# Attention softmax: the row maximum as the bias of the exponential on ScalarE instead of a subtraction on GpSimd

**Profile.** The page is one execution under the profiler, slowest core; times in us unless marked ns, Lnnn a source line. Parts: engine busy times, 40 slices in busy tenths (PEclk is TensorE's granted clock), DMA queues, the critical chain, the costliest instruction groups (busy, mean ns, idle before and its releaser), DMA issues.

```text
span 3058.3 us, 78240 instructions
## 1 busy us (share of the span) xinstructions
PE 2324.4 (76%) x29954; PEld 1864.8 (61%) x29954; DVE 1819.3 (59%) x6459; ACT 1638.5 (54%) x2465; POOL 1196.5 (39%) x1035
## 2 busy tenths in 40 slices
PE   1677787877788777888777878777877777878784
PEld 0566665666666666666666666666666666666663
DVE  2466556666556666566666557666557665567652
ACT  1555565555555555565555555545556555656552
POOL 3344334334334344344343344343344343344321
PEclk9788899888989888898888989888999888998997
DMA  2323443223443224433224443234432244432231
GB/s 73 80 65 93 98 98 87 55 60 93 98 98 79 56 65 96 98 94 82 54 65 98 98 95 68 59 73 97 99 87 63 53 93 98 98 84 63 60 81 35
DMA packets 243108, 243.76 MB, mean 80 GB/s; under 512 B 154362, under 2 KB 222122, under 8 KB 230314
## 3 DMA queue, kind: packets, MB, share of 16 engines
q1 hardware_dynamic: 236586, 221.70, 30.3%
q0 software_dynamic: 6144, 16.79, 2.5%
HBM read 137.66 MB, written 100.68 MB: 78 GB/s over the span
## 4 chain that ended last, share of the span: by engine, by line
PE 43%; DVE 20%; issue 17%; DMA 8%; ACT 6%; POOL 4%; DVEq 0%; POOLq 0%; SPq 0%; ACTq 0%
PE ps L817 12%; PE ps L829 12%; PE ps L933 6%; DMA orel<-o_dram 6%; DVE rows L671 5%; PE ps L893 4%; PE ps L915 3%; PE ps L836 3%; ACT parts L520 3%; DVE rq L742 3%; DVE xrk L781 3%; POOL rq L497 2%; DVE h L760 2%; DVE mrows L671 2%; DMA o_dram<-xrk 2%
## 5 line engine op out<-in xcount | busy, mean ns | idle before, releaser
L497 POOL TENSOR_TENSOR rq<-rq,mx 128x512 f32<-128x512 f32 x512 | 558.9, 1097 | 767.0 <-DVE mx L742 764.9
L520 ACT ACTIVATE rk<-ps 128x512 f32<-128x512 f32 x1024 | 611.9, 640 | 180.5 <-PE ps L817 99.0
L893 PE MATMUL ps<-ks,qs 96*128 96x128 bf16 x2048 | 522.4, 286 | 78.3 <-DVE rq L729 54.7
L742 DVE CUSTOM_DVE_ANT_0 rq<-ps,rq 128x128 f32<-128x128 f32 x2048 | 467.6, 285 | 145.2 <-PE ps L817 135.0
L817 PE MATMUL ps<-ident,rk 128*128 128x128 f32 x2048 | 532.7, 309 | 0.0
L729 DVE COPY rq<-ps 128x512 f32<-128x512 f32 x288 | 189.0, 685 | 348.7 <-PE ps L879 348.2
L572 ACT ACTIVATE rq<-rq 128x1024 f32<-128x1024 f32 x256 | 274.6, 1073 | 226.7 <-POOL rq L497 226.7
L817 PEld LDWEIGHTS ps<-ident,rk 128*128 128x128 f32 x2048 | 321.4, 157 | 105.2 <-issue 59.6
L893 PEld LDWEIGHTS ps<-ks,qs 96*128 96x128 bf16 x2048 | 244.7, 120 | 143.4 <-DVE rq L729 64.8
L817 PE MATMUL ps<-ident,rq 128*128 128x128 f32 x2048 | 305.8, 275 | 25.1 <-ACT rk L520 21.9
L879 PE MATMUL ps<-ks,eqw 99*128 99x64 bf16 x4096 | 251.6, 212 | 73.8 <-DVE rq L729 69.6
(11 more groups left out here) (80 smaller groups left out, 4219.5 us busy)
## 6 DMA issues: line engine op xcount, KB each, us to landing
o_dram<-xrk SPq DMA_DIRECT2D x128, 256.0 KB, 3.4
q_dram<-parts SPq DMA_DIRECT2D x64, 384.0 KB, 2.6
qs<-q_dram SPq DMA_DIRECT2D x64, 384.0 KB, 5.2
k_dram<-parts SPq DMA_DIRECT2D x64, 384.0 KB, 4.7
ks<-k_dram SPq DMA_DIRECT2D x64, 384.0 KB, 5.0
qs<-q_dram SPq DMA_DIRECT2D x64, 256.0 KB, 6.2
ks<-k_dram SPq DMA_DIRECT2D x64, 256.0 KB, 7.4
orel<-o_dram SPq DMA_DIRECT2D x32, 512.0 KB
```

The lines of the kernel that those rows point to most:

```text
L497: gps.tensor_tensor(part, part, mx[:, GB * u:GB * (u + 1)].unsqueeze(2).broadcast_to([P, GB, S]), ALU.subtract).then_inc(centred, 1)
L520: return nc.scalar.activation(dst, src, ACT.Copy)
L742: ins = vec.tensor_tensor_reduce(out=rq3[:, n, :], in0=ps[bank][:, b * S:(b + 1) * S], in1=rq3[:, n, :], scale=1.0, scalar=LOWEST, op0=ALU ...
L893: mm(dst, qs4[par][0:KR, u, :, b], ks4[par][0:KR, u, :, b], start=True, stop=False)
```

**Timings so far.**

- time, median of 3 runs: 3061.89 us (3055.8 to 3065.43)
- the profiled execution: 3060.09 us, span 3058.3 us
- TensorE (PE) busy: 2324.4 us, 76%
- VectorE (DVE) busy: 1819.3 us, 59%
- ScalarE (ACT) busy: 1638.5 us, 54%
- GpSimd (POOL) busy: 1196.5 us, 39%
- mean granted TensorE clock: 0.886
- chain that ended last: PE 43%, DVE 20%, issue 17%, DMA 8%, ACT 6%, POOL 4%

**Reference program.**

```python
content = einsum('bhld,bhmd->bhlm', q, k)
rel_k = einsum('bhld,lmd->bhlm', q, a_k)
rel_q = einsum('bhmd,lmd->bhlm', k, a_q)
pos_pos = einsum('lmd,lmd->lm', a_q, a_k)
scale = 1.0 / hd ** 0.5
logits = (content + rel_k + rel_q + pos_pos) * scale
attn = softmax(logits, axis=-1)
out = einsum('bhlm,bhmd->bhld', attn, v) + einsum('bhlm,lmd->bhld', attn, a_v)
```

**Patch.** GpSimd's subtraction is gone. VectorE finds the least value instead of the largest, since the sign of the logits is turned: the query weights and one of the relative tables are multiplied by -1/4 (minus the scale) once at the start. ScalarE computes exp(least - x), with the least value of each row as the bias of the activation, so it needs one instruction for each head and sequence (128 elements a row) where one covered two heads and four sequences (1024 elements). The exponential of a head follows one slot after its logits, and the transposes run 3 slots behind instead of 4.

```diff
-LAG = 4
+LAG = 3
...
-LOWEST = -3.4028234e38
+HIGHEST = 3.4028234e38
...
-        mx = sb("mx", [P, HB])
+        least = sb("least", [P, HB])
...
                 if attend and u >= 0:
-                    if u % 2 and 3 <= u < H + 3:
-                        steps.append(("exp", (u - 3) // 2))
                     if 0 < u <= H:
-                        steps.append(("centre", u - 1))
+                        steps.append(("exp", u - 1))
                     if 0 < v <= H:
                         steps.append(("prob_out", v - 1))
...
-            def centre(g, par, u):
-
-                pool.wait_ge(empty[2 + u % 2], n_logit(g, u) + 1)
-                part = rq3[:, GB * u:GB * (u + 1), :]
-                gps.tensor_tensor(part, part, mx[:, GB * u:GB * (u + 1)].unsqueeze(2).broadcast_to([P, GB, S]),
-                                  ALU.subtract).then_inc(centred, 1)
-
...
-            def exp(g, par, n):
-                act.wait_ge(centred, H * g + 2 * n + 2)
-                part = rq3[:, GB * 2 * n:GB * (2 * n + 2), :]
-                nc.scalar.activation(part, part, ACT.Exp, scale=SCALE).then_inc(exp_done, 1)
+            def exp(g, par, u):
+                act.wait_ge(empty[2 + u % 2], n_logit(g, u) + 1)
+                for n in range(GB * u, GB * (u + 1)):
+                    ins = nc.scalar.activation(rq3[:, n, :], rq3[:, n, :], ACT.Exp, bias=least[:, n:n + 1], scale=-1.0)
+                ins.then_inc(exp_done, 1)
...
             dve.wait_ge(const_in, N_CONST)
+            for t in (w_q[:, :], eqf[:, R - 1:3 * R]):
+                link(vec.tensor_scalar(t, t, -SCALE, None, ALU.mult))
...
                     ins = vec.tensor_tensor_reduce(out=rq3[:, n, :], in0=ps[bank][:, b * S:(b + 1) * S],
-                                                   in1=rq3[:, n, :], scale=1.0, scalar=LOWEST, op0=ALU.add,
-                                                   op1=ALU.max, accum_out=mx[:, n:n + 1])
+                                                   in1=rq3[:, n, :], scale=1.0, scalar=HIGHEST, op0=ALU.add,
+                                                   op1=ALU.min, accum_out=least[:, n:n + 1])
...
             def probT(g, par, u):
                 bank = 4 + u % 2
-                pe.wait_ge(exp_done, H // 2 * g + u // 2 + 1)
+                pe.wait_ge(exp_done, H * g + u + 1)
```

More of the change, by code:

```diff
@@ L177, in tower_kernel @@
         k_in = sem("k_in")
-        centred = sem("centred")
         exp_done = sem("exp_done")
@@ L195, in tower_kernel @@
         N_SETUP_G = 7
-        N_SETUP_V = 4 + 3 + 3 * 5 + 1 + 2 + 2
+        N_SETUP_V = 2 + 4 + 3 + 3 * 5 + 1 + 2 + 2
         EPS = (EPS_EMBED, EPS_NORM, EPS_NORM)
@@ L509, in _ @@
             steps = dict(gather=gather, position=position, root0=lambda g, par: inverse_root(0, g),
-                                gamma=gamma_, beta=beta_, root1=lambda g, par: inverse_root(1, g), centre=centre,
+                                gamma=gamma_, beta=beta_, root1=lambda g, par: inverse_root(1, g),
                                 residual=residual, root2=lambda g, par: inverse_root(2, g), square=square)
@@ L811, in _ @@
             pe.wait_ge(const_in, N_CONST)
-            pe.wait_ge(setup_v, 4 + 3)
+            pe.wait_ge(setup_v, 2 + 4 + 3)
             mm(ps[7][0:1, 0:TW], ones, prod, start=True, stop=True).then_inc(pp_sum, 1)
```

**After the run.** New time over old: 1.1219, so slower.

The changed kernel took 3432.15 us (median; 3429.78 to 3441.26) against 3060.96 us before: a ratio of 1.1219, 95% interval 1.1191 to 1.1247. It is 12% slower, outside the range of the prediction. The kernel before was measured again beside the experiments, and their ratios are to that: 3077.55 us beside the first four, 3078.70 and 3084.97 us beside the last two.

A forecast was written before the change was run, and what follows sets the result against it. TensorE was taken to set the pace, with ScalarE becoming as full; 3.0 us stretch less 2.2 us given back made 0.8 us a group, 26 us over 32 groups: 3085 us, range 2995 to 3175.

The forecast's parts named there:

- four stretches: Stage of logits, exponentials and transposes of a four-sequence group: ScalarE busy 6.88, 6.94, 7.48 and 8.07 us of ten each.
- the new work (10.1 us): ScalarE's short exponentials: 0.72 us more a head, for about 14 heads falling into the 40 us.
- 3 us a group: Same stage: ScalarE as full as TensorE, in a fixed order, was estimated to stretch each group by 3 us.
- slower (0.51): Chance given to the changed kernel being slower; faster had 0.37, same 0.12.
- 315 ns: ScalarE's exponential over 128 elements, estimated from 1073 ns for 1024 and 640 ns for 512; 1.26 us a head.
- the slow mixing step: VectorE's mixing, 747 ns at best, 1344 to 1410 median: four give 2.5 us a group, 1.1 us counted as gain.
- A gain of 1.1 us a group in the tail: End of a group, where the last head's subtraction was waited for: 1.1 us a group given back.

The follow-up runs named there:

- the first four: Changed kernel, exponential one slot later: 3119.56 us; changed kernel, LAG = 4: 3493.93 us; kernel before, short exponentials alone: 3149.30 us; kernel before, early exponential alone: 3569.05 us.
- the last two: Changed kernel, VectorE's minimum ahead of the subtractions: 3197.17 us; changed kernel, exponential a slot later and beta held until the normalising ended: 3046.12 us.

**Why the prediction was wrong.**

**The main cause.** The change made the kernel 12.2% slower because it issues each head's exponential one slot behind its logits, so that in ScalarE's fixed list it waits for VectorE's newest minimum. In the kernel before, an exponential covered two heads that were two and three slots old, so its input was mostly there when ScalarE came to it. In the changed kernel ScalarE stands still until the newest minimum is done; behind it in the list are the copies that split q and k into bf16 parts; VectorE's subtractions wait for these copies; and VectorE's next minimum stands behind the subtractions. The two engines take turns: 5.7 us a head in that stretch, where 3.6 us had been enough, and ScalarE idles 604 us for the minimum. The six slots of a group that hold these copies took 32.8 us instead of 22.7 us, 10.2 of the 11.6 us that a group lost. With only the exponential issued one slot later the changed kernel took 3119.56 us, 1.0136 times the kernel before instead of 1.1219. The other way round, the early place alone, put into the kernel before with 35 us more of ScalarE's work, took 3569.05 us (one execution) against 3077.55 us. And with the circle cut at its other end, VectorE's minimum put ahead of the subtractions, the changed kernel took 3197.17 us, 1.0378 times the kernel before.

**The step that failed: a sum of busy times in place of the wait that ends last.** The prediction added ScalarE's busy time in four stretches (29.4 us) to the new work (10.1 us), found 39.5 us of 40 and charged 3 us a group for it, with the words "in a fixed order". It never asked which of ScalarE's waits would end last in that order. The diff shows it: the step moved from heads two and three slots old to the head one slot old. This term was worth 10.8% of the time, some 10 us a group (0.108 x 3061 / 32), and was missing. The profile of the kernel before gave little warning: ScalarE had 6% of its chain, and waited 227 us ahead of the exponential where it waits 604 us after. That the prediction leaned to slower (0.51) is luck for the larger part: the cause that it named, more work on a full ScalarE, is worth 2.3% alone, as shown below, and the one that it did not name 10.8 of the 12.2 points.

**ScalarE's work was sized rightly.** The estimate was 315 ns for an exponential over 128 elements; busy time gives 652.4 / 2048 = 319 ns each, and four take 1.28 us. The median record of a single one is 387 ns, since successive ones overlap. The Trainium skill, "ScalarE: Activation LUTs", section "What ACT_TABLE_LOAD costs", gives about 280 ns + 0.833 ns an element for an activation with a per-partition bias, and an overlap of about 93 ns back to back. By that page I estimate 387 ns for one of 128 elements and 294 ns for each that follows; the trace agrees, with a median of 387 ns and (1.28 - 0.387) / 3 = 298 ns.

**What that work costs was right in size.** The prediction charged 3 us a group for ScalarE being full. With the short exponentials alone, in the place that they had before, the kernel took 3149.30 us against 3077.55 us, 2.3% (interval 2.0% to 2.7%), 72 us or 2.2 us a group. Of the 12.2% it explains a small part.

**GpSimd's leaving did free VectorE's mixing step, and it brought a new collision.** The prediction read the slow mixing step on VectorE as contention with GpSimd. That step fell from medians of 1344 and 1410 ns to 750 and 746 ns. What this alone was worth in time (1.1 us a group was forecast) no run separates. The changed kernel's rows (ns min/median/max):

```profile
L774 DVE SCALAR_TENSOR_TENSOR xrk<-normT,omur,xrk x64: 745/750/753, 213.7 to 3404.0; 128x512 f32<-128x512 f32 x64
L774 DVE SCALAR_TENSOR_TENSOR xrk<-normT,omuk,xrk x64: 743/746/752, 220.0 to 3406.0; 128x512 f32<-128x512 f32 x64
```

But GpSimd's subtractions had also kept its addition of beta back, the last step of the embedding's layer norm. Without them beta runs right behind the multiplication by gamma, and both hit VectorE's four normalising operations that open the mixer: 4.12 us before, 5.49 us after. TensorE's wait for them (total us, times, longest) in the kernel before:

```profile
PE ps L817 <- DVE mrows L671: 207.9, 32, 23.8
```

and in the changed kernel, with TensorE's wait ahead of the weighing by the values beside it (L908), for which the profile shows no releaser and which fell to 48.4 us with the exponential a slot later:

```profile
PE ps L810 <- DVE mrows L664: 246.9, 32, 22.7
PE ps L908 <- issue: 241.9, 96, 4.9
```

With the exponential a slot later and beta held until these operations were done, the kernel took 3046.12 us, 0.9883 (0.9844 to 0.9922) times the kernel before: the change and these two repairs together are worth 1.2%. What holding beta back would give without the change was not run. The Trainium skill, "SBUF — State Buffer", section "Who interferes with whom", says that VectorE and GpSimd share a port pair under an exclusive lock, and that a VectorE operation with two SBUF inputs contends with a GpSimd operation that reads SBUF. The trace agrees: the mixing step, with two such inputs, has medians of 750 and 746 ns without GpSimd's subtractions and of 1344 and 1410 ns with them.

**The shorter lag and the tail.** A gain of 1.1 us a group in the tail was forecast from the subtraction that no longer stands there. Beside a loss of 12.2% it could not show, and no run separates it. The shorter lag, which the change brought with it, did no harm: with four slots of lag the changed kernel took 3493.93 us (one execution) instead of 3432.15 us.

**What to carry to other kernels.**

When a step moves in an in-order list, look first at the age of its input there: a step that waits for the newest result of another engine holds up everything behind it, and if the other engine waits for any of that, both engines take turns, however idle they are. Here one slot of distance, in buffers that were there already, took the kernel from 3432 to 3120 us. When work leaves an engine, ask what it had kept apart: what follows it now starts earlier, and may meet another engine's critical operations.

**What the runs showed of the hardware.**

**After gaps TensorE ran at a lower clock.** In the changed kernel, in the stage of the circle, the granted clock was 1.00 (2.4 GHz) from 1590 to 1602 us; TensorE had been busy 0.05 of the 2 us from 1594 on and 0.50 of the 2 us from 1600 on. From 1604 to 1608 us the granted clock was 0.50 (1.2 GHz), and four matmuls of the k projection (128x512 each) took 3.78 us there, where four of the same shape had taken 1.98 us from 1597 on. The kernel before held 0.98 to 1.00 in this stage. Over the span the clock fell from 0.886 to 0.860, and TensorE's busy time for the same 29954 matmuls rose from 2324.4 to 2438.9 us; with the exponential a slot later it was 0.889 and 2328.5 us.

**VectorE's normalising operation waits for nearly a whole GpSimd operation.** It takes 399 ns at the shortest, and up to 2499 ns where it meets a GpSimd operation of 2.34 us. Four of them took 3.39 us beside one GpSimd operation of 2.33 us, 4.12 us beside one of 2.33 and one of 1.08 us, and 5.49 us beside two of 2.34 us.
